# A transformer layer with top-2 experts: keys and values from one product, biases in ScalarE's copies, and the helper steps of a batch placed one by one

**Profiler page.** One profiled execution on the slowest core, in us unless ns is written; L12 is line 12 of the kernel. 1 busy time (PEld: TensorE's weight loads), 2 busy tenths in 40 slices (PEclk: granted clock), 3 DMA queues, 4 the chain that ended last, 5 costly groups with the idle time before them and its releaser, 6 DMA issues. The chain is left out here.

```text
span 2766.6 us, 62394 instructions
## 1 busy us (share of the span) xinstructions
PE 2500.2 (90%) x19438; PEld 1660.0 (60%) x19438; DVE 2069.4 (75%) x5236; ACT 1507.8 (55%) x3388; POOL 1710.9 (62%) x3032
## 2 busy tenths in 40 slices
PE   3999999999999998999999999998738999999997
PEld 1556555555655555555555556555426887787664
DVE  2677787787778787877887877786536777777787
ACT  1466656655565665555656655655513444444554
POOL 4446666565666665566766656664337776667786
PEclk8999999999999999999999999999969999999999
DMA  7234333434433343454333444333236655654897
GB/s 218 78 108 140 113 109 114 131 108 134 131 111 116 105 131 110 114 143 135 116 116 111 125 126 135 114 101 97 74 77 186 176 162 172 182 159 147 292 349 241
DMA packets 278516, 388.04 MB, mean 140 GB/s; under 512 B 26610, under 2 KB 237170, under 8 KB 275124
## 3 DMA queue, kind: packets, MB, share of 16 engines
q1 hardware_dynamic: 250644, 308.49, 38.7%
q0 software_dynamic: 27552, 75.57, 8.0%
HBM read 193.34 MB, written 172.27 MB: 132 GB/s over the span
## 5 line engine op out<-in xcount | busy, mean ns | idle before, releaser
L917 DVE TENSOR_REDUCE negmax<-ps_d 128x2 f32<-128x768 f32 (+3 forms) x768 | 786.7, 1040 | 279.8 <-PE ps_d L695 267.5
L824 ACT ACTIVATE probs<-ps_a 128x512 f32<-128x512 f32 (+1 forms) x1408 | 717.2, 555 | 451.5 <-PE ps_a L711 435.9
L693 PE MATMUL ps_d<-ks,qs 96*128 96x128 bf16 (+3 forms) x2048 | 506.1, 311 | 107.7 <-DVE negmax L917 87.8
L709 PE MATMUL ps_a<-qs,ks 99*128 99x512 bf16 (+3 forms) x2048 | 517.3, 309 | 6.9 <-ACT probs L824 4.0
L693 PEld LDWEIGHTS ps_d<-ks,qs 96*128 96x128 bf16 x2048 | 205.4, 100 | 333.9 <-DVE negmax L917 179.2
L695 PE MATMUL ps_d<-mask_max,ident_bf 128*128 128x128 bf16 x2048 | 401.2, 224 | 0.0
L711 PE MATMUL ps_a<-mask_exp,ident_bf 128*128 128x128 bf16 x2048 | 390.7, 224 | 0.0
L1284 POOL DMA_INDIRECT y_dram<-ysb,to_row x286 | 281.5, 984 | 117.3 <-POOL pool_cell L177 108.5
L723 PE MATMUL ps_out<-probs,va 128*32 128x512 f32 (+3 forms) x4096 | 329.6, 440 | 0.0
L591 POOL TENSOR_TENSOR negmax_parts<-negmax,zero_heads 128x16 bf16<-128x16 f32 x128 | 27.8, 217 | 475.8 <-DVE negmax L917 459.2
L1357 PE MATMUL ps_gu<-wgu,rows_t 128*128 x1144 | 298.2, 383 | 10.1 <-DVE rows_t L1510 9.7
(11 more groups left out here) (188 smaller groups left out, 4848.8 us busy)
## 6 DMA issues: line engine op xcount, KB each, us to landing
qs<-q_stack_dram SPq DMA_DIRECT2D x32, 1536.0 KB, 10.3
rows<-sorted_dram SPq DMA_DIRECT2D x286, 129.0 KB, 2.2
y_in<-y_dram SPq DMA_DIRECT2D x32, 1024.0 KB, 7.5
q_stack_dram<-q_parts SPq DMA_DIRECT2D x64, 384.0 KB, 3.1
x_in<-in_x SPq DMA_DIRECT2D x32, 512.0 KB, 11.8
q_stack_dram<-q_parts SPq DMA_DIRECT2D x64, 256.0 KB, 3.4
x<-in_x SPq DMA_DIRECT2D x32, 512.0 KB
h_dram<-h SPq DMA_DIRECT2D x32, 512.0 KB, 3.0
```

The source lines that it names most:

```text
L693: pe.matmul(ps_d[:, number % 2, at:at + width], qs[0:KR, b % 2, h, j * P:(j + 1) * P], ks[0:KR, b % 2, g, 0:width], start=True, stop=False)
L709: pe.matmul(ps_a[:, number % 3, at:at + width], ks[0:KM, b % 2, g, j * P:(j + 1) * P], qs[0:KM, b % 2, g * HG + h0 + k, j * P:T], start=Tr ...
L824: act.activation(probs[:, at:at + nh * width], ps_a[:, number % 3, 0:nh * width], ACT.Exp) \
L917: dve.tensor_reduce(negmax[:, g % 2, j, h0:h0 + nh], src, AX_X, ALU.max, negate=True) \
```

**Old kernel.**

| | before |
|---|---|
| time, median of 3 (lowest to highest) | 2763.35 us (2762.82 to 2766.45) |
| the profiled execution: its time, its span | 2768.44 us, 2766.6 us |
| granted TensorE clock, mean of the span | 0.955 |
| PE busy | 2500.2 us (90%) |
| DVE busy | 2069.4 us (75%) |
| POOL busy | 1710.9 us (62%) |
| ACT busy | 1507.8 us (55%) |

**Reference program.**

```python
def _L0_attn_ref(x, Wq, bq, Wk, bk, Wv, bv, Wo, bo):
    q = (x @ Wq + bq).reshape(b, t, 16, 16).transpose(0, 2, 1, 3)
    k = (x @ Wk + bk).reshape(b, t, 4, 16).transpose(0, 2, 1, 3)
    v = (x @ Wv + bv).reshape(b, t, 4, 16).transpose(0, 2, 1, 3)
    k = jnp.repeat(k, 4, axis=1); v = jnp.repeat(v, 4, axis=1)
    q = _rope(q); k = _rope(k)
    scores = jnp.einsum('bhtd,bhsd->bhts', q, k) / 4
    scores = jnp.where(causal, scores, -jnp.inf)
    attn = jnp.einsum('bhts,bhsd->bhtd', softmax(scores), v)
    return attn.transpose(0, 2, 1, 3).reshape(b, t, 256) @ Wo + bo

def _L0_ffn_ref(x, gate_w, gate_b, ...):
    router = sigmoid(x @ gate_w + gate_b)
    values, indices = top_k(router, 2); values = values / sum(values)
    return x + shared_mlp(x) + sum(values * selected_expert_mlps(x))

x = x + _layernorm(_L0_attn_ref(_layernorm(x), ...))
x = x + _layernorm(_L0_ffn_ref(_layernorm(x), ...))
```

**Modification.** Keys and values come from one product of 128 output rows (64 of keys, 64 of values) where keys had one product of 128 (each key twice, once with its pairs swapped) and values another sixteen. The values are copied by ScalarE, turned by four transposes of TensorE and copied once more into place; the ones beside them are set once. The rotation of the keys reads swapped pairs by row ranges, in three VectorE operations instead of two. The value bias is added in ScalarE's copy of the heads, the router bias in that of the logits, and the router's exponential reads PSUM on ScalarE. Splits come in thirds, statistics, normalising, the residual and the choice of experts in halves, and each place in the turn is set anew.

```diff
 MISC = {
-    (0, 2): [("xt", 0, 2)],
-    (0, 3): [("xt", 1, 2), ("mt", 1, 0), ("ot", 0, -1)],
-    (0, 5): [("ot", 1, -1)],
-    (0, 9): [("cn", 0, -2)],
-    (0, 10): [("at", 0, -1), ("at", 1, -1)],
-    (1, 2): [("op", 0, -1)],
-    (1, 4): [("op", 1, -1)],
-    (1, 8): [("mt", 2, 0)],
-    (1, 10): [("qe", 0, 2), ("qe", 1, 2)],
-    (2, 2): [("mt", 3, 0), ("kk", 0, 2)],
-    (3, 1): [("v", 0, 2), ("ht", 0, -1), ("ht", 1, -1)],
-    (3, 2): [("rg", 0, -1)],
-    (3, 4): [("rt", 0, -1)],
-    (3, 5): [("mt", 0, 1)],
+    (0, 0): [("xt", 0, 2)],
+    (0, 4): [("xt", 1, 2)],
+    (0, 6): [("ot", 0, -1)],
+    (0, 7): [("ot", 1, -1)],
+    (0, 8): [("mt", 1, 0)],
+    (0, 9): [("cn", 0, -2), ("at", 0, -1), ("at", 1, -1)],
+    (0, 10): [("op", 0, -1)],
+    (1, 3): [("op", 1, -1)],
+    (1, 4): [("mt", 2, 0)],
+    (1, 6): [("qe", 0, 2)],
+    (1, 7): [("qe", 1, 2)],
+    (2, 1): [("mt", 3, 0)],
+    (2, 2): [("kk", 0, 2)],
+    (2, 4): [("vt", 0, 2)],
+    (3, 2): [("ht", 0, -1), ("mt", 0, 1), ("ht", 1, -1)],
+    (3, 3): [("rg", 0, -1)],
+    (3, 5): [("rt", 0, -1)],
 }
+MAX_AT = [[0, 2, 2, 5, 9, 10], [1, 2, 3, 4, 8, 9], [0, 1, 4, 5, 8, 9], [0, 1, 4, 6, 7, 10]]
+SUMS_AT = [10, 3]
 SIDE = {
-    "load_stacks": (0, 9),
-    "load_x_res": (1, 2),
-    "load_x": (1, 1),
-    "store_k": (3, 6),
-    "split2": (3, 10),
-    "weigh_choice": (0, 1),
-    "add_residual": (2, 0),
-    "stats_2": (2, 4),
+    "load_stacks": (1, 7),
+    "load_x_res": (2, 0),
+    "load_x": (0, 6),
+    "store_k": (3, 2),
+    "split2a": (3, 6),
+    "split2b": (3, 7),
+    "split2c": (3, 7),
+    "weigh_choice_a": (0, 4),
+    "weigh_choice_b": (0, 5),
+    "add_residual_a": (1, 9),
+    "add_residual_b": (1, 9),
+    "stats_2_a": (1, 10),
+    "stats_2_b": (2, 1),
...
 # turn_order
-            if e == 2:
+            if e == SUMS_AT[1]:
...
-            if e % 2 == 0:
-                order.append(((g, e), "M", ((g + 2) % G, e // 2), 0 if g < 2 else 1))
+            for u in range(NM):
+                if e == MAX_AT[g][u]:
+                    order.append(((g, e), "M", ((g + 2) % G, u), 0 if g < 2 else 1))
...
-FOR_DVE = ("M", "qe", "kk", "v", "ot", "op", "rt", "cn")
-FOR_ACT = ("E", "xt", "at", "ht", "mt", "rg")
+FOR_DVE = ("M", "qe", "kk", "ot", "op", "cn")
+FOR_ACT = ("E", "xt", "at", "ht", "mt", "rg", "rt", "vt")
...
 # TensorE
-                        ins = pe.matmul(ps, wq[:, c, arg, :] if step == "qe" else wk[:, c, :], h1t[:, c, :],
+                        ins = pe.matmul(ps, wq[:, c, arg, :] if step == "qe" else wkv[:, c, :], h1t[:, c, :],
                                         start=(c == 0), stop=(c == NC - 1))
-                elif step == "v":
-                    for j in range(NT):
-                        for c in range(NC):
-                            ins = pe.matmul(ps[:, j * P:(j + 1) * P], h1t[:, c, j * P:(j + 1) * P],
-                                            wv[:, c, :], start=(c == 0), stop=(c == NC - 1))
...
+                elif step == "vt":
+                    pe.wait_ge(v_t_ready, b + 1)
+                    for j in range(NT):
+                        ins = pe.transpose(ps[:, j * G * DH:(j + 1) * G * DH], v_t[:, j * P:(j + 1) * P],
+                                           ident[G * DH:P, G * DH:P])
...
 # ScalarE
+                    act.activation(gates[:, :, :], ps[:, 0:P].rearrange("p (j e) -> p j e", j=NT)[:, :, 0:E],
+                                   ACT.Exp, scale=-1.0).then_inc(a_taken, 1)
+                    act.wait_ge(a_taken, number + 1)
+                    act.activation(gates[:, :, :], gates[:, :, :], ACT.Identity, bias=act_bias[:, NC + 1:NC + 2]) \
+                        .then_inc(gates_exped, 1)
+                elif step == "vt":
+                    if b >= 3:
+                        act.wait_ge(weighed, P_NO["P", (G - 1, NT - 1), b - 3] + 1)
+                    act.copy(va[:, b % 3].rearrange("p j (g n) -> p (j g) n", g=G)[:, :, 0:DH],
+                             ps[:, 0:NT * G * DH].rearrange("p (k n) -> p k n", n=DH)).then_inc(a_taken, 1)
+                elif step == "at":
+                    act.activation(headst[:, arg, :], ps, ACT.Identity, bias=act_bias[:, arg:arg + 1]) \
+                        .then_inc(a_taken, 1)
...
+            def take_v_t(b):
+                number = D_NO["kk", 0, b]
+                act.wait_ge(d_full, number + 1)
+                act.copy(v_t, ps_d[G * DH:P, number % 2, 0:T]).then_inc(v_t_ready, 1)
...
 # VectorE
-                    for k in range(2):
-                        rows = slice(k * G * DH, (k + 1) * G * DH)
-                        ins = dve.scalar_tensor_tensor(out=roped_k[:, k, :], in0=ps[rows, :], scalar=bk[rows, :],
-                                                       in1=rope[rows, 2, :], op0=ALU.add, op1=ALU.mult)
-                    ins.then_inc(d_taken, 1)
-                elif step == "v":
...
-                    dve.tensor_tensor(va[:, b % 3], ps.rearrange("p (j n) -> p j n", j=NT),
-                                      bv[:, :].unsqueeze(1).to_broadcast([P, NT, G * 2 * DH]), ALU.add) \
-                        .then_inc(d_taken, 1)
+                    even, odd, both = slice(0, G * DH // 2), slice(G * DH // 2, G * DH), slice(0, G * DH)
+                    for dst, src, k in ((roped_k[:, 0, :], both, 2), (roped_k[even, 1, :], odd, 3)):
+                        dve.scalar_tensor_tensor(out=dst, in0=ps[src, :], scalar=bk[src, :], in1=rope[src, k, :],
+                                                 op0=ALU.add, op1=ALU.mult)
+                    dve.wait_ge(v_t_ready, b + 1)
+                    dve.scalar_tensor_tensor(out=roped_k[odd, 1, :], in0=ps[even, :], scalar=bk[even, :],
+                                             in1=rope[even, 3, :], op0=ALU.add, op1=ALU.mult).then_inc(d_taken, 1)
```

More of the change, by code:

```diff
@@ new lines @@
+    "load_x_res": (2, 0),
+    "load_x": (0, 6),
+    "store_q0": (2, 7),
+    "store_h2": (2, 5),
+    "store_q1": (3, 0),
+    "store_k": (3, 2),
+    "scatter0": (0, 7),
+    "scatter1": (1, 0),
+    "scatter2": (1, 2),
+    "scatter3": (1, 6),
+    "root_proj": (1, 2),
+    "root_2": (2, 6),
+    "root_1": (3, 2),
+    "split0a": (2, 0),
+    "split0b": (2, 4),
+    "split0c": (2, 5),
+    "split1a": (2, 7),
+    "split1b": (3, 0),
+    "split1c": (3, 1),
+    "split2a": (3, 6),
+    "split2b": (3, 7),
@@ new lines @@
+    "split2c": (3, 7),
+    "norm_proj_a": (1, 7),
+    "norm_proj_b": (1, 7),
+    "norm_2_a": (2, 10),
+    "norm_2_b": (2, 10),
+    "norm_1_a": (3, 10),
+    "norm_1_b": (3, 10),
+    "weigh_choice_a": (0, 4),
+    "weigh_choice_b": (0, 5),
+    "plan_ends": (0, 9),
+    "plan_tiles": (1, 0),
+    "plan_limits": (1, 6),
+    "stats_proj_a": (1, 3),
+    "stats_proj_b": (1, 3),
+    "moments_proj": (1, 3),
+    "add_residual_a": (1, 9),
+    "add_residual_b": (1, 9),
+    "stats_2_a": (1, 10),
@@ L116 @@
+    "stats_2_b": (2, 1),
+    "moments_2": (2, 2),
+    "stats_1_a": (2, 0),
+    "stats_1_b": (2, 9),
+    "moments_1": (3, 3),
+    "choose": (3, 9),
 }
@@ L252, in layer @@
         wq = sb("wq", [P, NC, 2, P])
-        wk = sb("wk", [P, NC, P])
+        wkv = sb("wkv", [P, NC, P])
         bq = sb("bq", [P, 2])
         bk = sb("bk", [P, 1])
-        rope = sb("rope", [P, 3, T])
-        wv = sb("wv", [P, NC, G * 2 * DH])
-        bv = sb("bv", [P, G * 2 * DH])
+        rope = sb("rope", [P, 4, T])
         wo = sb("wo", [P, NC, D])
@@ L261, in layer @@
         gate_w = sb("gate_w", [P, NC, 2 * E])
-        gate_b = sb("gate_b", [P, E])
+        act_bias = sb("act_bias", [P, NC + 2])
         wgu = sb("wgu", [P, E + 1, NC, 2 * I])
@@ L297, in attention_phase @@
         v[n] for n in ("q_stack_dram", "k_stack_dram", "h2_dram", "sorted_dram", "plan_dram"))
-    (wq, wk, bq, bk, rope, wv, bv, wo, bo, gate_w, gate_b, wgu, wd) = (
-        v[n] for n in ("wq", "wk", "bq", "bk", "rope", "wv", "bv", "wo", "bo", "gate_w", "gate_b", "wgu", "wd"))
+    (wq, wkv, bq, bk, rope, wo, bo, gate_w, act_bias, wgu, wd) = (
+        v[n] for n in ("wq", "wkv", "bq", "bk", "rope", "wo", "bo", "gate_w", "act_bias", "wgu", "wd"))
     (ident, ident_bf, mask_max, mask_exp, before, ones_bf, iota_e, token) = (
@@ L323, in attention_phase @@
         roped_q = sb("roped_q", [P, 2, 2, T])
-        roped_k = sb("roped_k", [G * DH, 2, T])
+        roped_k_v_t = sb("roped_k_v_t", [P, 2, T])
+        roped_k, v_t = roped_k_v_t[0:G * DH], roped_k_v_t[G * DH:P, 0]
         rest = sb("rest", [P, T])
@@ L350, in attention_phase @@
         logits_t = sb("logits_t", [P, P])
-        logits = sb("logits", [P, NT, E])
         gates = sb("gates", [P, NT, E])
@@ L393, in attention_phase @@
         heads_t_ready = sem("heads_t_ready")
-        gates_exped = sem("gates_exped")
+        gates_exped, v_t_ready = sem("gates_exped"), sem("v_t_ready")
         chosen_ready = sem("chosen_ready")
@@ L410, in _ @@
             loads = [(wq[:, :, :, :].rearrange("p c o n -> p c (o n)"), a["wq"].rearrange("(c p) n -> p c n", p=P)),
```

(171 more changed lines are left out.)

31 lines of the change are left out of this document (1 added, 30 removed).

**After the run.** The edit cost 1.7% of the run time.

The kernel after takes 2812.71 us (median of eight runs, 2807.22 to 2817.37), the kernel before 2766.52 us in the same comparison. The ratio is 1.0168, 95% interval 1.0156 to 1.0179: 1.7% slower. The profiled execution took 2814.08 us with a span of 2811.9 us and a mean granted clock of 0.923.

What follows compares the result with a forecast made beforehand. The prediction took TensorE to set the pace in the attention phase. Gains of 58 us (matmuls) and 47 us (choice of experts) less 16 us of new waits gave 89 us: 2675 us, range 2620 to 2748 us.

Steps and rivals of the forecast that it cites:

- TensorE sets the pace in the attention phase: Attention phase: TensorE idles almost only where score products for the maxima wait for VectorE, 3.0 us a batch.
- The saving of matmuls: TensorE's stream: sixteen value products (2.35 us a batch) go, four transposes (about 0.5 us) come; 1.8 us a batch, 58 us.
- The wait for the choice of experts: TensorE's long wait for VectorE early in the turn: cut in two and moved, it halves, saving 1.5 us a batch, 47 us.
- the two gains: Fewer matmuls in TensorE's stream, 58 us, and half the wait for the choice of experts, 47 us.
- the term for new waits: Later loads of stacked queries and keys, residual right behind: about 0.5 us a batch of new waits, 16 us lost.
- The way to the other side that was named: Residual lands late, VectorE blocks in its add, TensorE stands at the key product: 160 us lost, 2818 us; chance of slower 0.11.

**Why the prediction was wrong.**

The forecast was 2675 us (2620 to 2748), 89 us less than before; measured were 2812.71 us, 46 us more.

The main cause: the change loads the next batch's stacked queries and keys later in the turn, behind a load that waits for ScalarE, and the residual input right behind them. With that load alone put back, the kernel took 2555.63 us instead of 2812.71 us, and 7.7% less than the kernel before. With the load alone made late in the kernel before, that took 3009.59 us instead of 2767 us.

- **That TensorE sets the pace in the attention phase** was right. With the late load taken away it was busy for 1384.88 of 1400 us.
- **The saving of matmuls**, forecast at 1.8 us a turn, was nearly right. The value products went (47.2 us in 23 turns, 2.05 us each) and the transposes came (0.46 us): 1.6 us of work. It was no saving by itself: with every step back in its old place the kernel took 2859.46 us, 3.3% more than before, with 1.9 and 1.1 us of new waits a turn.
- **The wait for the choice of experts**, forecast to lose half of its 3.0 us a turn, went almost whole: 68.0 us became 1.7 us. That VectorE's choice of experts made this wait agrees with the trace, but the way it ended was not the one forecast, a piece cut in two and moved: the operations also became shorter. The conversion took 1201 ns before, beside GpSimd's split of the keys, and 181 ns after, when that split was over. How much this did and how much the cut was not separated. The clock that TensorE lost behind this wait was not counted either: with the late load taken away the mean clock was 1.00, against 0.96 before, by an estimate 2.4 us a turn. So the two gains, forecast at 105 us together, were undersized: without the late load the kernel took 211 us less than before.
- **The step that failed is the term for new waits**, put at 0.5 us a turn. It was 4.8 us of standing (109.6 us in 23 turns): 85.7 us for the stacks, 3.7 us a turn, and 23.9 us at the key and value product, 1.0 us a turn. The prediction had the landing time of 10.3 us and the later place (nine of a group's eleven blocks later, not the two thirds it named), but did not set one against the other, nor ask which load SyncE would issue just before. The new place is four blocks ahead of the first use, by an estimate 5.5 us at 60.51 us for a turn of 44 blocks. The load could not leave until ScalarE had copied the third group's maxima. In one turn of the trace it left at 965.5 us and TensorE wanted the data at 972.7 us: 7 us for a transfer of 10.
- **The granted clock was missing from the sum.** It fell during a stand of 3.8 us and was 0.50 for 10 us, and the product of keys and values took 1046 ns a matmul instead of 606 ns in the run with the load put back. Taking the load away shortened a turn by 8.43 us: 4.77 us of standing and, as the rest, 3.7 us from the clock, which agrees with 7.6 us of work done at half speed. The Trainium skill, page "TensorE: Matmul & The Clock Gate", section "HAM oscillation — how this bites in real kernels", describes this pattern, a wait for a DMA in each round after which the next round starts at half clock; the trace agrees, with 0.50 from 975 to 985 us.
- **The way to the other side that was named**, a residual that lands late and holds TensorE for 5 us a turn, gave 2818 us, close to the 2813 us measured, but that nearness is luck: the residual was not the larger part, and VectorE's 6.6 us of waiting for it cost TensorE 1.0 us a turn directly, not 5. With the residual alone put back the kernel took 2703.86 us, 109 us less; the other 148 us needed the stacks. That is 3.9 us a turn: 1.0 us is the stand that the residual made at TensorE, 0.5 us a shorter wait for the stacks (3.2 us), and the rest, about 2.3 us, is put down to the clock, which was low for about 3.5 us instead of 10. Whether the second stand alone held the clock down was not tested, since the first stand became shorter too.

The net effect per turn, before against after, by the trace: matmul work 1.6 us less, standing 1.1 us more (4.9 against 3.8 us, the lost wait for the choice of experts taken off), and by an estimate 1.3 us more lost to the clock (mean 0.92 against 0.96, without the part of it that fell into standing). The sum is 0.8 us more; a turn grew from 60.51 to 61.70 us, so 0.4 us is left unexplained. The change contains a gain of over 200 us that its own load placement undid.

**What to carry to other kernels.**

When a DMA is moved in an in-order queue, read what stands before it there: it leaves when the one ahead of it is released, not when its own data are ready. Compare the time from that release to the first use with its time to landing, and put small loads that are wanted soon ahead of big ones. A stand of TensorE that returns each turn costs its own length and, here, about three quarters as much again in work at half clock (3.7 us beside 4.8), so price both. An operation's time in a trace holds only for what ran beside it: when a neighbour is moved, read it again.

**What the runs showed of the hardware.**

- The granted clock fell in the middle of a stand: TensorE stopped at 972.7 us, the clock was 0.95 in the microsecond from 974 and 0.50 from 975 us. It was still 0.50 after four microseconds of work (976.5 to 980.6 us), and a second stand of 0.9 us followed; it came back at 985 us. In the kernel with the residual loaded early, which has no second stand and in the turn shown a first one of 2.5 us, it was back after about 3.5 us. In the kernel before, a stand of 2.9 us (1038.9 to 1041.7 us) was followed by 0.50 from about 1043 us.
- A 512 KB load issued 0.5 us behind 1.9 MB of stacks took 11.9 us to land, and 4.0 us where it went out ahead of them. The Trainium skill, page "DMA: Bandwidth & Descriptors", section "Queues, rings and completion order", says that each DMA engine takes a queue's descriptors in order; the trace agrees with 11.9 against 4.0 us.
- Small VectorE operations took several times as long beside a GpSimd operation on 64 x 512 elements: a conversion of 128 x 8 elements 1201 ns on average where GpSimd's split ran, 181 ns where it did not; two comparisons of 128 x 64 elements 1.39 against 0.43 us. The split was not moved alone.
